# Masks put into PSUM by ScalarE and VectorE, x normalised ahead of its transpose, and a new order of the attention's TensorE work

## The edit

Six of the eight turned masks are no longer put into PSUM by TensorE: ScalarE copies five (`seed_mask_T`), VectorE one, each once the maxima of that bank have been read; TensorE keeps the fourth group of each batch. x is normalised first (batch 0 on VectorE, batch 1 on GpSimd), turned, and multiplied by the plain weight; the centred weight is gone. The masks arrive turned, and the identity and the mask change places in both kinds of mask matmul. The conversion of the second mask moves from GpSimd to VectorE. `ctx_w` is issued ahead of `q_w`. `second_scores(1)` and `subtract_max(1)` now stand ahead of `sum_over_keys(0, 2)` and `(0, 3)`. `wall_ps` and `bo_ps` move to bank 1, so they wait for the second exponential of batch 0. `spread_weights(1)` stands ahead of `shared_down(1)`.

```diff
 # ScalarE
+            def copy_xnT(j):
+                act_e.wait_ge(s_xnT_ps, j + 1)
+                act_e.activation(xnT[:, j, :], xnT_ps, ACT.Copy).then_inc(s_xnT, 1)
+
+            def seed_mask_T(j, g):
+                act_e.wait_ge(s_mask[j], 1)
+                act_e.wait_ge(s_max, GROUPS * j + g + 1)
+                act_e.activation(second(j, g).rearrange("p (i q) -> p i q", q=P),
+                                 mask_add[:, j, :].unsqueeze(1).to_broadcast([P, IN_GROUP, P]), ACT.Copy).then_inc(s_seed, 1)
...
+            act_e.dma_start(ctx_sb[:, :], ctx_w[:, :]).then_inc(s_ctx, 16)
             act_e.dma_start(q_sb[:, :], q_w[:, :]).then_inc(s_q, 16)
-            act_e.dma_start(ctx_sb[:, :], ctx_w[:, :]).then_inc(s_ctx, 16)
...
-            scale_queries(0)
             act_e.wait_ge(s_v_ps, 2)
             act_e.activation(vT[:, 1, :], v_ps(1), ACT.Identity, bias=q_c("bv")).then_inc(s_vT1, 1)
+            copy_xnT(0)
             copy_qT(0)
-            copy_xT(1)
             act_e.wait_ge(s_v_only0, 1)
             act_e.activation(vT[:, 0, :], v_ps(0), ACT.Identity, bias=q_c("bv")).then_inc(s_vT0, 1)
-            scale_queries(1)
+            copy_xT(1)
+            seed_mask_T(0, 0)
+            copy_xnT(1)
...
             copy_qT(1)
+            seed_mask_T(0, 1)
+            seed_mask_T(0, 2)
             act_e.activation(tanh_g[:, :], q_c("gates"), ACT.Tanh).then_inc(s_tanh, 1)
             act_e.wait_ge(s_maxT_ps, 1)
             act_e.activation(maxT[:, 0, :], maxT_ps(0), ACT.Copy).then_inc(s_maxT[0], 1)
+            seed_mask_T(1, 0)
+            seed_mask_T(1, 1)
 # TensorE
-            pe.matmul(wq_ps, centre, q_c("wq"), start=True, stop=True).then_inc(s_wq_ps, 1)
             pe.wait_ge(s_ctx, 16)
             project_values(0)
-            pe.wait_ge(s_wq, 1)
-            natural_queries(0)
             project_values(1)
+            turn_normed(0)
...
             put_mask(0, 0)
-            turn_queries(0)
-            for g in range(1, GROUPS):
-                put_mask(0, g)
-            pe.wait_ge(s_vT1, 1)
-            turn_x(1)
+            put_mask(0, 1)
...
+            project_queries(0)
+            put_mask(0, 2)
+            put_mask(0, 3)
...
                 first_scores(0, g)
-            natural_queries(1)
+            pe.wait_ge(s_vT1, 1)
+            turn_x(1)
...
+            pe.wait_ge(s_xT, 2)
             pe.matmul(gate_ps, centre, wo_c("gate"), start=True, stop=True)
...
             put_mask(1, 3)
-            turn_queries(1)
-            put_mask(1, 0)
+            turn_normed(1)
+            pe.wait_ge(s_xnT, 2)
+            put_mask(1, 1)
+            project_queries(1)
             pe.wait_ge(s_keys, 2)
             pe.wait_ge(s_gate, 1)
             put_mask(1, 2)
             pe.wait_ge(s_qT, 2)
-            put_mask(1, 1)
+            put_mask(1, 0)
...
                 first_scores(1, g)
-            put_mask_T(0, 0)
-            put_mask_T(0, 1)
-            put_mask_T(0, 2)
             transpose_max(0)
             pe.wait_ge(s_maxT[0], 1)
-            put_mask_T(0, 3)
+            put_mask_T(0, SEEDED)
...
             subtract_max(0)
-            pe.wait_ge(s_max, GROUPS + 1)
+            sum_over_keys(0, 0)
+            pe.wait_ge(s_probs, 2)
             pe.matmul(wall_ps, wo_c("wo"), frame[:, :], start=True, stop=True).then_inc(s_wall_ps, 1)
-            put_mask_T(1, 1)
-            put_mask_T(1, 2)
+            sum_over_keys(0, 1)
             transpose_max(1)
-            sum_over_keys(0, 0)
-            sum_over_keys(0, 1)
             pe.wait_ge(s_wall, 1)
             pe.matmul(bo_ps, wall[:, P:2 * P], q_c("bk"), start=True, stop=True).then_inc(s_bo_ps, 1)
             pe.wait_ge(s_maxT[1], 1)
-            put_mask_T(1, 3)
-            sum_over_keys(0, 2)
-            pe.wait_ge(s_bo, 1)
-            put_mask_T(1, 0)
-            sum_over_keys(0, 3)
+            put_mask_T(1, SEEDED)
             pe.wait_ge(s_q_only, 2)
+            pe.wait_ge(s_seed, SEEDED + 2)
+            pe.wait_ge(s_seed_dve, 1)
             for g in range(GROUPS):
                 second_scores(1, g)
             subtract_max(1)
+            sum_over_keys(0, 2)
+            sum_over_keys(0, 3)
             pe.wait_ge(s_xbT, 1)
             residual(0)
             project_out(0)
...
+            spread_weights(1)
             shared_down(1)
-            spread_weights(1)
 # VectorE
             dve.tensor_copy(maxT[:, 1, :], maxT_ps(1)).then_inc(s_maxT[1], 1)
+            dve.tensor_copy(second(1, 2).rearrange("p (i q) -> p i q", q=P),
+                            mask_add[:, 1, :].unsqueeze(1).to_broadcast([P, IN_GROUP, P])).then_inc(s_seed_dve, 1)
             dve.wait_ge(s_wall_ps, 1)
```

More of the change, by code:

```diff
@@ L39 @@
 TOP_K = 2
+SEEDED = GROUPS - 1
 PAD = EXPERTS - 1
@@ L94, in build @@
         xT = sb("xT", [P, LOCAL, P])
-        wq_c = sb("wq_c", [P, P])
-        qn = sb("qn", [P, LOCAL, P])
+        xn = sb("xn", [P, LOCAL, P])
+        xnT = sb("xnT", [P, LOCAL, P])
         qT = sb("qT", [P, LOCAL, P])
@@ L154, in build @@
         neg_gate = frame[:, 2 * P:2 * P + EXPERTS]
-        wq_ps = bank(2, 0, P)
         k_ps = bank(6, 0, LOCAL * P)
         gate_ps = bank(6, LOCAL * P, EXPERTS)
-        wall_ps = bank(4, 0, P + NAT)
-        bo_ps = bank(4, P + NAT, 1)
+        wall_ps = bank(1, 0, P + NAT)
+        bo_ps = bank(1, P + NAT, 1)
         def xT_ps(j):
-            return bank((0, 6)[j], 0, P)
+            return bank((4, 6)[j], 0, P)
         def v_ps(j):
             return bank(7 - j, 0, P)
-        qn_ps = bank(4, 0, P)
-        qT_ps = bank(5, 0, P)
+        xnT_ps = bank(5, 0, P)
+        qT_ps = bank(4, 0, P)
         def first(j, g):
@@ L209, in build @@
                                     "lowest", "table", "tanh", "head_rows"))
-        (s_stat, s_mv, s_ve, s_rstd, s_xT_ps, s_xT, s_wq_ps, s_wq, s_qn_ps, s_qn, s_qT_ps, s_qT, s_q_only) = (
-            sem(f"s_{n}") for n in ("stat", "mv", "ve", "rstd", "xT_ps", "xT", "wq_ps", "wq", "qn_ps", "qn", "qT_ps", "qT",
-                                    "q_only"))
+        (s_stat, s_mv, s_ve, s_rstd, s_xT_ps, s_xT, s_xnT_ps, s_xnT, s_qT_ps, s_qT, s_q_only, s_seed, s_seed_dve) = (
+            sem(f"s_{n}") for n in ("stat", "mv", "ve", "rstd", "xT_ps", "xT", "xnT_ps", "xnT", "qT_ps", "qT", "q_only",
+                                    "seed", "seed_dve"))
         (s_v_ps, s_vT0, s_vT1, s_v_only0, s_v_only1, s_k_ps, s_keys) = (
             sem(f"s_{n}") for n in ("v_ps", "vT0", "vT1", "v_only0", "v_only1", "k_ps", "keys"))
-        s_mask = [sem(f"s_mask{j}") for j in range(LOCAL)]
+        s_mask, s_xn = ([sem(f"s_{n}{j}") for j in range(LOCAL)] for n in ("mask", "xn"))
         (s_gate, s_wall_ps, s_wall, s_bo_ps, s_bo, s_xbT) = (
@@ L290, in _ @@
                                q_c("head_scale").unsqueeze(2).to_broadcast(every), ALU.mult).then_inc(s_v_only1, 1)
-            pool.wait_ge(s_masks, 16)
-            pool.tensor_scalar(mask_add[:, 1, :], mask_in[:, 1, :], 0.0, MASKED, ALU.is_equal, ALU.mult)\
-                .then_inc(s_mask[1], 1)
             pool.wait_ge(s_ve, 2)
             pool.tensor_tensor(rstd[:, 1:2], var_eps[:, 1:2], power[:, :], ALU.pow).then_inc(s_rstd, 1)
+            pool.wait_ge(s_rstd, 2)
+            pool.tensor_scalar(xn[:, 1, :], x_sb[:, 1, :], mean_var[:, 1, 0:1], rstd[:, 1:2], ALU.subtract, ALU.mult)\
+                .then_inc(s_xn[1], 1)
             only_queries(0)
@@ L405, in project_values, with turn_normed, project_queries @@
                 pe.matmul(v_ps(j), ctx_c("wv"), ctx_c("ctx")[:, j * P:(j + 1) * P], start=True, stop=True).then_inc(s_v_ps, 1)
[L407 to L413, removed]
+            def turn_normed(j):
+                pe.wait_ge(s_xn[j], 1)
+                pe.transpose(xnT_ps, xn[:, j, :], ident).then_inc(s_xnT_ps, 1)
+            def project_queries(j):
+                pe.wait_ge(s_xnT, j + 1)
+                pe.matmul(qT_ps, q_c("wq"), xnT[:, j, :], start=True, stop=True).then_inc(s_qT_ps, 1)
             def put_mask(j, g):
-                pe.matmul(first(j, g), ident16[:, :], mask_add[:, j, :].unsqueeze(1).to_broadcast([P, IN_GROUP, P]),
+                pe.matmul(first(j, g), mask_add[:, j, :], ident16[:, :].unsqueeze(1).to_broadcast([P, IN_GROUP, P]),
                           start=True, stop=False)
@@ L425, in put_mask_T @@
                 pe.wait_ge(s_max, GROUPS * j + g + 1)
-                pe.matmul(second(j, g), mask_add[:, j, :], ident16[:, :].unsqueeze(1).to_broadcast([P, IN_GROUP, P]),
+                pe.matmul(second(j, g), ident16[:, :], mask_add[:, j, :].unsqueeze(1).to_broadcast([P, IN_GROUP, P]),
                           start=True, stop=False)
@@ L431, in second_scores @@
                 pe.matmul(second(j, g), vT[rows, j, :], q_only[rows, j, :, :], start=False, stop=False,
-                          tile_position=(g * QUAD, 0))
+                          tile_position=(g * QUAD, 0), skip_group_check=(g < SEEDED))
```

(44 more changed lines are left out.)

## The computation

```python
v = proj(value, Wv, bv); k = proj(key, Wk, bk); q = proj(layernorm(x), Wq, bq)
scores = einsum('bhqd,bhkd->bhqk', q, v) / sqrt(8)
scores = where(mask == 0, -1e9, scores)
attn = softmax(scores, axis=-1)
x = x + tanh(g_xattn) * (einsum('bhqk,bhkd->bhqd', attn, k) merged @ Wo.T + bo)
h = layernorm(x)                      # sigmoid router, best of 2 groups, top 2 of 8 experts
x = x + tanh(g_ffn) * (sum_e cw_e * relu(h @ up_e)**2 @ down_e + relu(h @ sup)**2 @ sdown)
```

## Baseline

| | |
|---|---|
| median of 3 runs | 38.99 us (38.95 to 39.16) |
| the profiled execution's own time | 39.3 us |
| its span on the slowest core (core 4) | 37.5 us |
| spans of cores 0 to 7 | 37.0, 34.8, 34.5, 35.8, 37.5, 35.0, 35.6, 37.2 us |
| busy: TensorE, VectorE, ScalarE, GpSimd | 30.2, 21.2, 13.5, 10.7 us |
| chain of waits by engine | TensorE 57%, VectorE 14%, DMA 13%, ScalarE 3%, issue 3% |
| eight mask matmuls with queries on the partitions, mean of one | 485 ns |
| eight mask matmuls with keys on the partitions, mean of one | 383 ns |
| VectorE row maxima over 128x512, mean of one | 684 ns |
| ScalarE exponential over 128x512, mean of one | 604 ns |

### Its profile

How to read it: one execution, slowest core, us unless ns; L and a number is a source line. 1 busy time by engine, 2 the same in 40 slices (tenths; PEclk the granted TensorE clock), 3 DMA queues, 4 the chain that set the end, 5 groups by cost and what they waited for, 6 DMA issues and landing times.

```text
span 37.5 us, 825 instructions; the slowest of 8 cores (34.5 to 37.5 us)
## 1 busy us (share of the span) xinstructions
PE 30.2 (81%) x307; PEld 18.7 (50%) x307; DVE 21.2 (56%) x76; ACT 13.5 (36%) x36; POOL 10.7 (28%) x26
## 2 busy tenths in 40 slices
PE   1997706999999899699999999999892699949300
PEld 1330406444257223345755739898690699829100
DVE  0971711930049987992521291809989798849300
ACT  0078200632306600207940009960078729700000
POOL 4300240098960370000007200080005770280000
PEclk9999999655599999999999999999999999999999
DMA  0094941089600000000000000000000000000210
GB/s 0 8 156 86 290 139 39 0 171 407 243 20 0 0 0 0 0 17 0 0 0 0 0 0 0 0 17 0 9 0 0 0 0 0 0 0 0 70 54 16
DMA packets 1587, 1.63 MB, mean 44 GB/s; under 512 B 176, under 2 KB 1328, under 8 KB 1584
## 3 DMA queue, kind: packets, MB, share of 16 engines
q1 hardware_dynamic: 1152, 1.25, 12.1%
q10 hardware_dynamic: 432, 0.34, 3.3%
HBM read 1.46 MB, written 0.13 MB: 42 GB/s over the span
## 4 chain that ended last, share of the span: by engine, by line
PE 57%; DVE 14%; DMA 13%; ACT 3%; issue 3%; POOL 2%; ACTq 1%; DVEq 0%; POOLq 0%
DMA ctx_sb<-ctx_w 13%; PE ps L421 7%; PE ps L416 6%; PE ps L431 6%; PE ps L426 6%; PE ps L489 6%; PE ps L473 4%; PE ps L452 3%; PE ps L479 3%; DVE inv L628 2%; PE ps L457 2%; PE ps L405 2%; PE ps L556 2%; PE ps L409 2%; POOL rstd L256 2%
## 5 line engine op out<-in xcount | busy, mean ns | idle before, releaser
L613 DVE TENSOR_REDUCE neg_max<-ps 128x4 f32<-128x512 f32 x8 | 5.0, 684 | 3.1 <-PE ps L421 3.1
L331 ACT ACTIVATE probsT<-ps 128x512 f32<-128x512 f32 x8 | 4.1, 604 | 5.1 <-PE ps L438 5.1
L496 PE MATMUL ps<-const-bfloat16-1.0 128*128 128x512 bf16 x7 | 3.1, 588 | 0.8 <-PEq L832 0.8
L416 PE MATMUL ps<-mask_add,ident 128*128 128x512 bf16 x8 | 3.2, 485 | 0.2 <-ACT frame L375 0.2
L452 PE MATMUL ps<-probsT,keys 128*32 128x128 f32 x64 | 3.3, 279 | 0.0
L457 PE MATMUL ps<-probsT,ones_pad 128*32 128x128 f32 x64 | 3.2, 273 | 0.0
L473 PE MATMUL ps<-x1cT,up_sb 128*128 128x128 f32 x24 | 3.2, 275 | 0.0
L256 POOL TENSOR_TENSOR rstd<-var_eps,power 128x1 f32<-128x1 f32 x2 | 1.1, 570 | 6.7 <-DVE var_eps L640 6.7
L473 PEld LDWEIGHTS ps<-x1cT,up_sb 128*128 128x128 f32 x24 | 3.0, 194 | 0.0
L349 ACT ACTIVATE relu<-ps 128x512 f32<-128x512 f32 (+1 forms) x4 | 1.9, 489 | 2.9 <-PE ps L473 2.9
L426 PE MATMUL ps<-ident,mask_add 128*128 128x512 bf16 x8 | 2.6, 383 | 0.4 <-ACT maxT L379 0.4
(11 more groups left out here) (107 smaller groups left out, 55.2 us busy)
## 6 DMA issues: line engine op xcount, KB each, us to landing
up_sb<-up_w SPq DMA_DIRECT2D x1, 384.0 KB, 3.3
down_sb<-down_w SPq DMA_DIRECT2D x1, 384.0 KB, 4.4
ctx_sb<-ctx_w ACTq DMA_DIRECT2D x1, 192.0 KB, 4.7
x_sb<-x SPq DMA_DIRECT2D x2, 64.0 KB, 3.7
mask_in<-masks SPq DMA_DIRECT2D x1, 128.0 KB, 4.4
out<-x SPq DMA_DIRECT2D x2, 64.0 KB, 1.5
q_sb<-q_w ACTq DMA_DIRECT2D x1, 72.0 KB, 3.0
wo_sb<-wo_w SPq DMA_DIRECT2D x1, 72.0 KB, 4.4
```

The source lines that it names most:

```text
L331: act_e.activation(probsT[:, j, g, :, :].rearrange("p i q -> p (i q)"), second(j, g), ACT.Exp)\
L416: pe.matmul(first(j, g), ident16[:, :], mask_add[:, j, :].unsqueeze(1).to_broadcast([P, IN_GROUP, P]), start=True, stop=False)
L496: pe.matmul(bank(3), nc.const_aps.tensor(1.0, [P, P], BF16), nc.const_aps.tensor(1.0, [P, BANK], BF16), start=True, stop=True)
L613: dve.tensor_reduce(neg_max[:, j, g * IN_GROUP:(g + 1) * IN_GROUP], first(j, g).rearrange("p (i k) -> p i k", k=P), AX.X, ALU.max, negate= ...
```

## Expected

The prediction took TensorE's matmuls to bound the stretch from the context's landing to batch 0's output projection. Its terms, 1.0 + 0.6 - 0.4 - 0.2 - 0.5 = +0.5 us, led to 39.4 us, range 38.1 to 40.3.

## On the chip

Change in run time: +6.5%.

| | before | after |
|---|---|---|
| median | 39.08 us (38.95 to 39.21, 4 runs) | 42.13 us (41.31 to 42.45, 4 runs) |
| ratio to the kernel before | | 1.065, 95% interval 1.050 to 1.080 |
| profiled execution: time, span of the slowest core | 39.3 us, 37.5 us | 41.31 us, 39.5 us |
| spans of its eight cores | 34.5 to 37.5 us | 37.4 to 37.8 us, and one of 39.5 us |
| TensorE, ScalarE, VectorE busy on the slowest core | 30.2, 13.5, 21.2 us | 30.7, 16.2, 22.3 us |

The account below looks back on a forecast made before the run.

Parts of the forecast that it names:

- The direction: Whole kernel: slower than before by over 0.5%, given chance 0.54; faster by over 0.5% had 0.34, within 0.5% 0.12.
- the pause's price: Ahead of batch 1's turned scores: VectorE mask about 0.6 us and scaled weight 0.48 us, counted as delay only.
- the front: Kernel start: context issued 0.42 us earlier lands 0.4 us earlier, and batch 0's front saves 0.2 us.
- The stretch behind batch 1's first scores: From those scores to batch 0's projection: 8.97 us before, 10.0 in the new order, 1.0 us later.
- The query chain of batch 1: Queries queue on ScalarE behind a mask copy and the copied transpose, keys behind them: about 0.6 us later.
- The way named as the strongest to the other side: Near half clock from about 6.6 to 10.3 us: earlier context keeps clock up, some 1.3 us back, time 38.2 us.
- Spreading the weights ahead of the shared products: At the kernel's end: weights spread ahead of 0.71 us of shared products, saving about 0.5 us.
- Six matmuls fewer on TensorE: Context landing to batch 0's output projection: six turned masks leaving are worth about 1.5 us, expected eaten by new waits.

## Looking back

### Why the prediction was wrong

The direction was right and the size was not: forecast were 39.4 us, up to 40.3, measured were 42.13. (The forecast's terms add up to +0.5 us on 38.99, a tenth more than the 39.4 that it named.)

**The step that failed is the pause's price.** The forecast walked through the new order and counted the wait for the scaled weight only as delay; what it said of the clock was about the front, and as a gain. On the chip TensorE paused 1.31 us in front of batch 1's turned scores. On the slowest core of the traced execution the granted clock fell to half about 1 us after this pause and stayed there for 3.4 us. In each of the six executions on record one to five of eight cores (18 of 48 core executions) had the same mean clock as that core, and spans about 2 us longer than the rest; where in the kernel the clock fell on the other 17 was not traced. The core with the fall took 13.25 us from batch 1's first scores to batch 0's projection, one without 11.62 us: 1.63 us that stood in no term of the sum, and since the slowest core sets the time they count in full. With four useless matmuls in the pause no core in 32 had such a clock and the time was 40.34 us instead of 42.13, still just above the forecast's range. That run was on a chip where the kernel before had none in 56 either, so the pause as the trigger is well supported but not proven: 30 of 48 core executions had the pause and kept the clock. The trace of the kernel before had such a row in it, ahead of its own fall at 6.9 us, a wait of 1.51 us for the context:

```profile
5.94 0.49 PE L405 MATMUL ps<-ctx_sb 128*128 128x128 f32 x2 [1.51 <-DMA ctx_sb<-ctx_w]
```

The granted clock moved between two levels, full pace (2.4 GHz, 0.22 us a 512-column bf16 matmul) and half (1.2 GHz, 0.43 us). The Trainium skill, page "TensorE: Matmul & The Clock Gate", section "What's actually happening", says that half rate is the default state and activity lifts it. The trace agrees: all kernels here begin with matmuls at 0.43 to 0.45 us each, and reach 0.22 us only after at least 3.5 us.

**The main cause of the outcome is the new TensorE order around batch 1's turned scores.** It has two effects: it takes away the sums that would have filled TensorE's wait for the scaled weight, and it bares batch 0's reciprocal and division. With only batch 0's four sums put together again, ahead of that wait, the kernel took 39.34 us instead of 42.13 (the kernel before took 39.24 us beside it); the way from batch 1's first scores to batch 0's projection shrank from 11.62 to 9.84 us, and no core's mean clock was under 0.988. The same two lines moved in the kernel before cost it 1.1 us (40.69 against 39.61 us): there TensorE still has masks to put, waits only some 0.3 us, and the projection comes 0.76 us later, behind the bared reciprocal.

**The stretch behind batch 1's first scores, forecast 1.0 us longer, was 1.58 us longer** on a core at full clock. The mechanism was as described, and most of the difference came ahead of the scaled weight: the exponentials started 2.25 us after those scores (forecast 2.1), the sums of group 1 ended at 4.75 (4.4), the bias product ended at 6.6 (6.1), the subtraction at 8.1 (7.7), the projection started at 10.55 (10.0).

**The query chain of batch 1, forecast 0.6 us longer, was 1.46 us longer** (first scores to first scores 4.91 us on core 0, 3.45 before). The turn of x had moved from before batch 0's scores to behind them, with its copy on ScalarE, and both came whole into the chain: with them put back (and the first mask copy moved) it was 4.24 us. The forecast's reason, a queue on ScalarE behind the first mask copy, did not come about: on core 6 that copy ended at 9.76 us, and ScalarE then waited 0.61 us for TensorE before it copied the turned, normalised x at 10.37 us. The remaining 0.8 us stay with the rest of the query chain (turn, copy, projection and copy of the normalised x); they were not taken apart further.

**The front, forecast 0.6 us shorter, was 2.4 us shorter** between the slowest cores. The context landed 2.7 to 3.0 us after its issue instead of 3.2 to 4.7, and the chain never waited for it. About 1.7 of the 2.4 us are the clock: core 3 of the kernel before, which kept full clock and whose context landed only 0.2 us earlier than on the slowest core, ended batch 0's first scores at 9.09 us, the slowest core at 10.78. On the five cores of the kernel before that were at full clock by 5.2 us and kept it, batch 0's first scores began at 6.7 to 8.0 us, on its three slow cores at 9.1 to 9.4, and in the changed kernel on all cores at 6.8 to 7.2. The exchange of the two transfers was not enough by itself: with the context issued first in the kernel before, nothing was gained (39.27 against 39.24 us), as TensorE then waited for the query weights, which the change had also made unneeded so early. The change without the exchange was not run. The way named as the strongest to the other side, an early context that keeps the clock up, did happen, and was eaten by the fall of the clock later.

**Spreading the weights ahead of the shared products, forecast 0.5 us, brought 0.15 us net.** The wait between the finished weights and their spreading fell from 0.53 us (32.43 to 32.96) to 0.05 us; the way from batch 0's projection to these weights grew by 0.27 us.

Six matmuls fewer on TensorE did pay: with all masks back on it the median span was 38.6 us, against 37.7 us for the changed kernel's cores that kept the clock. The mask copies were neither a loss nor enough. Put together for the slowest cores: 2.40 gained, 1.41, 1.58 and 1.63 lost, 0.15 gained is 2.07 us more span; the medians differ by 3.05 us. The rest is that the profiled executions are not the median ones: the slowest cores of the four timed executions had a median span of 40.1 us, 0.6 more than the profiled one; the profiled execution before took 39.3 us, 0.2 more than its median; and the time outside the slowest core's span was 2.0 us instead of 1.8.

### What to carry to other kernels

A wait put in front of TensorE costs its length, and half clock may follow it, as it did behind 1.31 us here on some cores and behind 0.3 to 0.7 us on none: look for such a row in the profile of the kernel at hand, and move real work into the pause. When work is reordered so that one chain starts earlier, list what had been running under the other chain's slow single steps (here a reciprocal of 0.96 us): that step is now bare. With eight cores the time is the slowest core's, so an event that hits each core one time in three hits nearly every run.

### What the runs showed of the hardware

With a pause of TensorE of 1.3 us, 18 of 48 core executions had a stretch at half clock (a mean clock of 0.956 to 0.958), which the one traced among them has right behind the pause; with the pause at 0.3, 0.44 and 0.72 us there was none in 32 each. The latter three ran on a chip where the kernel before had none in 56. On a second chip the kernel before had 12 in 104, and the changed kernel with both the sums and x's turn put back 5 in 80, none of them located. Which cores are hit changed from run to run.

The time at which TensorE first reached full clock differed between the cores of one execution, and it marks the slow ones. The trace's records of the clock start only with this rise, and the page prints the stretch ahead of it as full, so that the pace there has to be read from the durations. Two lines of the timeline of core 0 of the kernel before, whose records start at 9.0 us; the three mask matmuls ahead of that are at half pace:

```profile
7.60 1.49 PE L416 MATMUL ps<-mask_add,ident 128*128 128x512 bf16 x3
...
9.14 1.14 PE L421 MATMUL ps<-v_only,qT 32*128 32x512 f32 x8
```

In that execution the records start at 3.5 to 5.2 us on six cores and at 9.0 and 9.5 us on cores 0 and 7. These two and core 4, whose clock fell again at 6.9 us, have the spans of 37.0 to 37.5 us; the other five have 34.5 to 35.8. In the changed kernel they start by 6.8 us on seven cores (core 5 has no record). With batch 0's four sums together again they start at 7.7 and 7.9 us on the two cores with 36.8 and 37.0 us, and by 6.8 us on the six with 35.5 to 36.2; with only the context's transfer put first, at 8.4 to 9.7 us on the three with 36.8 to 37.3 us, and by 6.8 us on the five with 35.2 to 36.1. So the slow cores of the kernel before and of these two variants were slow from the front. What delays the rise was not shown.

One small VectorE operation was five times as long in one place. Two lines of the timeline of core 6 of the changed kernel, and between them the GpSimd operation that ran beside the second:

```profile
4.80 0.22 DVE L621 TENSOR_SCALAR mask_add<-mask_in 128x128 bf16<-128x128 int32 x1
...
5.53 1.04 POOL L289 TENSOR_TENSOR v_only<-vT,q_sb 128x512 f32<-128x512 f32 x1 [0.88 <-ACT vT L369]
5.60 1.05 DVE L621 TENSOR_SCALAR mask_add<-mask_in 128x128 bf16<-128x128 int32 x1
```

The same conversion takes 0.22 us alone and 1.05 us when it starts under GpSimd's product, and it ends 0.08 us behind it; on the other seven cores it takes 0.83 to 1.02 us in this place. The Trainium skill, page "SBUF — State Buffer", section "Who interferes with whom", says that VectorE and GpSimd share a port pair under an exclusive lock, so that the later of the two stands still; the trace agrees, with 1.05 us against 0.22. Here it cost nothing, as the first maxima came only at 8.37 us.
